# First attention: keys stacked in two steps, shorter fills; third attention: the shift read in PSUM

**Profile.** One profiled execution on the slowest core, in us unless ns is written; L12 is line 12 of the kernel. 1 busy time (PEld: TensorE's weight loads), 2 busy tenths in 40 slices (PEclk: granted clock), 3 DMA queues, 4 the chain that ended last, 5 costly groups with the idle time before them and its releaser, 6 DMA issues.

```text
span 345.2 us, 5737 instructions; the slowest of 8 cores (338.2 to 345.2 us)
## 1 busy us (share of the span) xinstructions
PE 292.1 (85%) x2199; PEld 176.4 (51%) x2199; DVE 216.7 (63%) x506; ACT 179.7 (52%) x368; POOL 115.1 (33%) x90
## 2 busy tenths in 40 slices
PE   0837877999998779989887889999869999988897
PEld 0533443666655435554643445444347555744696
DVE  5737873546327498698756555999889920335562
ACT  1550233566555504554664447999969950132362
POOL 6669172305693547223019497000000000010120
PEclk9995998999999989999998899999999999999999
DMA  6498595302200000000000000000000000591000
GB/s 150 130 217 134 149 331 214 112 27 73 60 2 0 19 2 0 2 2 2 4 2 0 0 0 2 0 0 1 1 2 0 2 0 0 143 368 63 0 4 6
DMA packets 10795, 19.17 MB, mean 56 GB/s; under 512 B 3079, under 2 KB 9523, under 8 KB 10256
## 3 DMA queue, kind: packets, MB, share of 16 engines
q1 hardware_dynamic: 10382, 17.62, 17.9%
q10 hardware_dynamic: 386, 1.19, 1.3%
HBM read 14.17 MB, written 0.05 MB: 41 GB/s over the span
## 4 chain that ended last, share of the span: by engine, by line
PE 49%; DVE 19%; ACT 12%; DMA 6%; SPq 6%; POOL 4%; issue 3%; DVEq 0%; ACTq 0%; POOLq 0%
PE psum L388 47%; ACT arena L1170 6%; DVE tops L1464 5%; DMA pack_layer<-in_layer 5%; DVE xn L1418 2%; SPq L1958 2%; POOL row_stat L1254 1%; SPq L1946 1%; SPq L1952 1%; POOL added L1303 1%; SPq L1977 1%; DMA pack_tokens<-in_tokens 1%; POOL rk L1313 1%; DVE queries L1494 1%; ACT arena L1182 1%
## 5 line engine op out<-in xcount | busy, mean ns | idle before, releaser
L1002 ACT ACTIVATE arena<-psum 121x800 f32<-121x800 f32 x40 | 33.5, 839 | 53.4 <-PE psum L388 53.3
L1254 POOL TENSOR_TENSOR row_stat<-row_stat,exponents 100x1 f32<-100x1 f32 x9 | 4.9, 546 | 134.2 <-DVE row_stat L1414 134.2
L388 PE MATMUL psum<-arena,queries 96*100 96x361 bf16 (+1 forms) x144 | 35.1, 343 | 11.1 <-DMA arena<-arena 6.7
L1459 DVE CUSTOM_DVE_ANT_0 mask_words<-psum,mask_words 100x722 bf16<-100x722 f32 x32 | 28.3, 907 | 22.9 <-PE psum L388 22.7
L388 PE MATMUL psum<-qeff,xkT 128*121 128x400 f32 (+2 forms) x104 | 36.7, 505 | 1.5 <-ACT arena L1170 1.1
L1170 ACT ACTIVATE arena<-psum,kbias,rk 121x100 f32<-121x100 f32 (+2 forms) x104 | 35.2, 446 | 4.8 <-PE psum L388 4.8
L388 PE MATMUL psum<-arena 121*9 121x100 f32 (+4 forms) x888 | 37.4, 252 | 0.0
L1313 POOL TENSOR_TENSOR rk<-n,exponents 121x16 f32<-121x16 f32 x12 | 35.1, 2929 | 1.0
L388 PE MATMUL psum<-arena,ctxn 121*128 121x400 f32 (+1 forms) x96 | 32.7, 500 | 3.0 <-ACT arena L1182 3.0
L388 PEld LDWEIGHTS psum<-arena 121*9 121x9 f32 (+4 forms) x888 | 25.7, 97 | 13.0 <-issue 8.1
L1464 DVE TENSOR_REDUCE tops<-psum 100x1 f32<-100x722 f32 x32 | 26.9, 902 | 7.6 <-PE psum L388 7.5
(11 more groups left out here) (384 smaller groups left out, 468.3 us busy)
## 6 DMA issues: line engine op xcount, KB each, us to landing
arena<-arena SPq DMA_DIRECT2D x24, 180.5 KB, 4.6
arena<-in_expert_W SPq DMA_DIRECT2D x2, 2048.0 KB, 13.6
pack_layer<-in_layer SPq DMA_DIRECT2D x1, 2757.0 KB, 22.6
pack_layer<-in_layer SPq DMA_DIRECT2D x1, 1810.5 KB, 17.8
ctxT<-in_ctxT SPq DMA_DIRECT2D x2, 361.0 KB, 5.4
pack_layer<-in_layer SPq DMA_DIRECT2D x1, 696.5 KB, 24.6
ctxn<-in_ctx SPq DMA_DIRECT2D x1, 665.5 KB
arena<-in_ctx SPq DMA_DIRECT2D x1, 665.5 KB
```

The costliest lines, as they stand in the source:

```text
L388: return pe.matmul(o, l, r, start=start, stop=stop, skip_group_check=True)
L1002: taken(act.activation(P3[0:CK, d % PROBS, :, :], slot(s, CK, GW), ACT.Exp))
L1254: pool.tensor_tensor(row_stat[0:T, 1:2], row_stat[0:T, 0:1], exponents[0:T, 0, 0:1], ALU.pow).then_inc(sem("deviation_inverted"), 1)
L1459: last = dve.tensor_tensor_reduce(masked[:, n % 2, :, :], slot(s, T, KQ), mask_rows[:, k0:k0 + 2 * KQ].rearrange("p (a k) -> p a k", a=2), ...
```

**Starting point.**

| what | before |
|---|---|
| median of 3 runs | 346.79 us |
| the profiled execution | 346.99 us |
| span of its slowest core (7) | 345.2 us |
| TensorE busy | 292.1 us (85%) |
| VectorE busy | 216.7 us (63%) |
| ScalarE busy | 179.7 us (52%) |
| GpSimd busy | 115.1 us (33%) |
| DMA moved | 19.17 MB |

**Computes.**

```python
# first: 16 heads of 8 numbers, keys and values from ctx, a mask of 100 x 1444
qh = _split_heads(q @ Wq.T + bq)
kh = _split_heads(k @ Wk.T + bk)
vh = _split_heads(v @ Wv.T + bv)
attn = jnp.einsum('bhqc,bhkc->bhqk', qh, kh) * SCALE
attn = jnp.where(mask == 0, -jnp.inf, attn)
attn = jax.nn.softmax(attn, axis=-1)
out = jnp.einsum('bhqk,bhkc->bhqc', attn, vh)
...
# third: 16 heads of 64 numbers; keys are the context rows and the 100 tokens (latents)
kv = jnp.concatenate([xn @ Wkv, ln @ Wkv], axis=1)
qn = rmsnorm(q, qn_g) * scale
kn = rmsnorm(k, kn_g)
sim = jnp.einsum('bhid,bhjd->bhij', qn, kn)
attn = jax.nn.softmax(sim.astype(jnp.float32), axis=-1).astype(sim.dtype)
out = jnp.einsum('bhij,bhjd->bhid', attn, v)
```

**Patch.** The weight columns of the first attention's keys are reordered on ScalarE (and the bias by a matmul of one column), so that the pairs of the first 8 heads stand in rows 0 to 63. Twelve transfers stack those for both halves of the keys, the mask for the keys is then loaded on SyncE's queue (it was on ScalarE's), and six more transfers stack the other pairs. GpSimd sets the ones beside the values alone, not the whole tile, fills the stacks' further rows pair by pair, and treats the mask in four pieces. The statistics of the context rows move to later steps. In the third attention the chunks go in the order 0 to 11 and the latent keys last, each subtraction reads the shift in PSUM, the copies of it to SBUF are gone, and the latent values are weighed ahead of chunk 11, where they were behind chunk 0.

The diff, with context lines cut:

```diff
@@ -115,7 +115,7 @@
     steps = attention_steps(layer)
-    later = {("exp", 0, 0): ("context_stats", 0), ("exp", 0, 2): ("context_stats", 1), ("exp", 3, 1): ("key_mask",),
+    later = {("exp", 0, 3): ("context_stats", 0), ("exp", 0, 5): ("context_stats", 1), ("exp", 3, 1): ("key_mask",),
              ("exp", 1, 1): ("keys1", 0), ("exp", 1, 2): ("affine",), ("exp", 1, 3): ("keys1", 1),
@@ -157,7 +157,7 @@
 COUNTED = DH + 1
-SHIFT_ORDER = (NCH, *range(NCH))
+VALUES_AFTER = NCH - 2
 PAIR_OF_ONES = 1.0 + 0x3F80 / 2 ** 23
@@ -285,11 +285,12 @@
         affine = sb("affine", [D, 2])
+        key_bias0 = sb("key_bias0", [D, 1])
         qk3 = sb("qk3", [D, D + 1])
...
         shares2 = sb("shares2", [T, H])
-        warm = sb("warm", [1, 2])
+        warm = sb("warm", [1, 3])
         in_pair = sb("in_pair", [STACK, 2])
@@ -372,6 +373,12 @@
+        def by_pair_half(columns):
+            return columns.rearrange("p (j a b) -> p a j b", j=2 * HD, a=2)
+        keys0_weights, pairs_halved = basis, slot_prep[:, 0:D]
         def bank(i, parts, cols):
@@ -421,7 +428,7 @@
                     k0 = (2 * half + i) * KQ
-                    m = mm(bank(s + i, D, KQ), W["ka1" if layer else "k0"], ctxT[:, k0:k0 + KQ])
+                    m = mm(bank(s + i, D, KQ), W["ka1"] if layer else keys0_weights[:, :], ctxT[:, k0:k0 + KQ])
                 m.then_inc(ring.full, 1)
@@ -467,7 +474,12 @@
-                            pe.wait_ge(sem("keys_stacked_%d_%d" % (layer, half)), 16 * 6)
+                            if layer:
+                                pe.wait_ge(sem("keys_stacked_1_%d" % half), 16 * 6)
+                            elif g < GROUPS // 2:
+                                pe.wait_ge(sem("early_keys_stacked_%d" % half), 16 * 6)
+                            else:
+                                pe.wait_ge(sem("late_keys_stacked"), 16 * 6)
                             ring.after_emptied(pe, ("stack", layer, g // 2))
@@ -611,10 +623,13 @@
             pe.wait_ge(sem("tokens_loaded"), 16)
+            pe.wait_ge(sem("keys_loaded"), 16)
+            pe.wait_ge(sem("pair_halves_placed"), 1)
+            pe.wait_ge(sem("accumulators_set"), 1)
+            mm(bank(7, D, 1), pairs_halved, W["bk0"]).then_inc(sem("key_bias_drawn"), 1)
             turn_tokens(0)
...
             project("query0", W["q0"])
-            pe.wait_ge(sem("keys_loaded"), 16)
             for half in range(2):
@@ -775,7 +790,7 @@
                 pe.wait_ge(sem("query_maxima_ready"), half + 1)
-                s = ring2.fill(pe, ("shift2", half), "act")
+                s = ring2.fill(pe, ("shift2", half), "dve")
                 for k in range(8):
@@ -790,15 +805,16 @@
                     if j % 2 == 0:
-                        pe.wait_ge(sem("probs2_ready"), 2 * (c + 1) + j // 2 + 1)
+                        pe.wait_ge(sem("probs2_ready"), 2 * c + j // 2 + 1)
                     m = mm(bank(4 + j, D, GW), ctxn[0:rows[c], c, :], S_all[0:rows[c], c, j * GW:(j + 1) * GW],
...
                         m.then_inc(sem("contexts_weighed"), 1)
-                if c == 0:
+                if c == VALUES_AFTER:
...
                     for half in range(2):
+                        pe.wait_ge(sem("probs2_ready"), 2 * NCH + half + 1)
                         value_slots.append(ring2.fill(pe, ("values2", half), "dve"))
@@ -935,9 +951,9 @@
-            def load_table(function):
-                act.activation(warm[0:1, 0:1], warm[0:1, 1:2], function)
+            def load_table(function, at=0):
+                act.activation(warm[0:1, at:at + 1], warm[0:1, 1:2], function)
@@ -1032,7 +1048,8 @@
                             for h in range(2):
-                                act.wait_ge(sem("keys_stacked_0_%d" % h), 16 * 6)
+                                act.wait_ge(sem("early_keys_stacked_%d" % h), 16 * 6)
+                            act.wait_ge(sem("late_keys_stacked"), 16 * 6)
                             act.wait_ge(sem("mask_rows_placed"), 1)
@@ -1050,20 +1067,26 @@
             load_table(ACT.Exp)
+            act.wait_ge(sem("tokens_loaded"), 16)
+            act.wait_ge(sem("keys_loaded"), 16)
+            halves = "p (a j b) -> p a j b"
+            act.copy(pairs_halved.rearrange(halves, a=2, b=4), by_pair_half(ident))
+            act.copy(keys0_weights[:, :].rearrange(halves, a=2, b=4), by_pair_half(W["k0"])
+                     ).then_inc(sem("pair_halves_placed"), 1)
             copy_tokens(0)
             act.dma_start(mask_rows_in, A["mask_rows"]).then_inc(sem("mask_rows_loaded"), 16)
-            act.dma_start(mask_keys_in[0:CK, :, :], A["mask_keys"]).then_inc(sem("mask_keys_loaded"), 16)
             act.wait_ge(sem("identb_loaded"), 16)
...
+            act.wait_ge(sem("key_bias_set"), 1)
             for half in range(2):
...
                 act.activation(kparts[:, 0, k0:k1].rearrange("p (a k) -> p a k", a=2), slot(s, D, KQ), ACT.Identity,
-                               bias=W["bk0"][:, 0:1]).then_inc(sem("keys0_part0"), 1)
+                               bias=key_bias0[:, 0:1]).then_inc(sem("keys0_part0"), 1)
                 act.wait_ge(sem("keys0_rest"), half + 1)
@@ -1174,18 +1197,13 @@
             load_table(ACT.Exp)
-            for k, c in enumerate(SHIFT_ORDER):
+            for c in range(NCH + 1):
                 for half in range(2):
-                    act.wait_ge(sem("scores_shifted"), 2 * k + half + 1)
+                    act.wait_ge(sem("scores_shifted"), 2 * c + half + 1)
                     cols = slice(half * 2 * GW, (half + 1) * 2 * GW)
...
                     act.activation(scores, scores, ACT.Exp).then_inc(sem("probs2_ready"), 1)
-                    if k == 0:
-                        s = ring2.take(act, ("shift2", half), "act")
-                        act.copy(mB[:, cols].rearrange("p (a k) -> p a k", a=2), slot(s, 128, GW)
-                                 ).then_inc(ring2.emptied["act"], 1)
-            load_table(ACT.Gelu)
+            load_table(ACT.Gelu, 2)
             act.wait_ge(sem("contexts_weighed"), 1)
@@ -1261,24 +1279,33 @@
             invert_deviation()
-            pool.memset(Vo.rearrange("p s c h d -> p (s c h d)"), 1.0)
-            pool.memset(own_Vo.rearrange("p h d -> p (h d)"), 1.0).then_inc(sem("value_ones_set"), 1)
+            pool.memset(Vo.rearrange("p s c h d -> p (s c h) d")[:, :, HD], 1.0)
+            pool.memset(own_Vo[:, :, HD], 1.0).then_inc(sem("value_ones_set"), 1)
+            def fill(words, rows, value):
+                pieces = words[STACK:rows, :].rearrange("p (h k) -> p h k", h=H // 2)
+                for pair in range(H // 2):
+                    i = pool.memset(pieces[:, pair, :], value)
+                i.then_inc(sem("shift_ones_placed"), 1)
             pool.wait_ge(sem("value_ones_set"), 1)
-            pool.memset(stack_words[0][STACK:STACK + SHIFT_ROWS, :], PAIR_OF_ONES).then_inc(sem("shift_ones_placed"), 1)
+            pool.wait_ge(sem("keys0_part2"), 2)
+            fill(stack_words[0], STACK + SHIFT_ROWS, PAIR_OF_ONES)
             pool.wait_ge(sem("shift_ones_placed"), 1)
             pool.wait_ge(sem("mask_keys_loaded"), 16)
-            pool.tensor_scalar(mask_keys[0:CK, :, :], mask_keys_in[0:CK, :, :], 0, OFF, ALU.is_equal, ALU.mult
-                               ).then_inc(sem("mask_keys_placed"), 1)
+            for c in range(0, NCH, 3):
+                i = pool.tensor_scalar(mask_keys[0:CK, c:c + 3, :], mask_keys_in[0:CK, c:c + 3, :], 0, OFF,
+                                       ALU.is_equal, ALU.mult)
+            i.then_inc(sem("mask_keys_placed"), 1)
             pool.wait_ge(sem("mask_keys_placed"), 1)
...
-                pool.memset(words[STACK:rows, :], value).then_inc(sem("shift_ones_placed"), 1)
+                fill(words, rows, value)
                 pool.wait_ge(sem("shift_ones_placed"), k + 2)
@@ -1634,6 +1661,8 @@
             normalise_tokens()
+            dve.wait_ge(sem("key_bias_drawn"), 1)
+            dve.tensor_copy(key_bias0[:, :], bank(7, D, 1)).then_inc(sem("key_bias_set"), 1)
             split_queries("query0", W["bq0"], 0)
@@ -1643,9 +1672,11 @@
                 dve.wait_ge(sem("keys0_part0"), half + 1)
+                if half == 0:
+                    dve.wait_ge(sem("key_bias_set"), 1)
                 s = ring.take(dve, ("keys0", half), "dve")
                 pair = "p (a k) -> p a k"
-                i = dve.scalar_tensor_tensor(out=rest0[:, k0:k1].rearrange(pair, a=2), in0=slot(s, D, KQ), scalar=W["bk0"],
+                i = dve.scalar_tensor_tensor(out=rest0[:, k0:k1].rearrange(pair, a=2), in0=slot(s, D, KQ), scalar=key_bias0[:, :],
                                              in1=kparts[:, 0, k0:k1].rearrange(pair, a=2), op0=ALU.add, op1=ALU.subtract)
@@ -1810,19 +1841,19 @@
-            for k, c in enumerate(SHIFT_ORDER):
+            for c in range(NCH + 1):
                 r = rows[c]
...
                     cols = slice(half * 2 * GW, (half + 1) * 2 * GW)
```

(28 more changed lines are left out.)

**Predicted.** The prediction took SyncE's queue and the landing of layer 1's weights to bound the head, and TensorE the third attention's loop. Its terms, 2.5 + 3.1 = 5.6 us off 346.8, gave 341.2 us, 8 times in 10 between 337.5 and 345.

**Outcome.** Change in run time: +2.6%.

The kernel after takes 356.07 us, the median of 4 runs (354.09 to 358.31), against 347.14 us before; the ratio is 1.0264, with a 95% interval of 1.0177 to 1.0351. It is slower; whether by more than 2%, the interval leaves open.

What follows compares the result with a forecast made beforehand.

Steps and rivals of the forecast that it cites:

- the landing of the weights was put 2.5 us earlier, and the end was to see only that from the head: Head: SyncE's queue leaves the stacking near 21 us, so layer 1's weights land 2.5 us earlier; the end gains only that.
- The path to the end does not run through the maxima.: First attention: the chain follows SyncE's queue, which waits 17.82 us for layer 1's weights, landing at 55.5 us.
- The fill beside the normalisation goes, the maxima begin some 7 us earlier.: Head: short GpSimd fills take about 2.8 us off VectorE's 3.12 us normalisation; with later stalls gone, maxima begin 7 us earlier.
- The third attention's weighing starts 3.1 us earlier and the end keeps it.: Third attention: chunk 0's exponential comes first, TensorE weighs 3.1 us earlier; as the loop's slowest engine it passes that on.
- The strongest other way: Head: mask and late stacks push the weights' landing 3 to 4 us later, TensorE's clock drops; 347.5 us, no chance given.

**Why the prediction was wrong.**

Forecast were 341.2 us and a gain; measured were 356.07 us and a loss of 2.6%. The mechanism that decided the time was not in the prediction.

**Main cause.** The key mask's last chunk, 113 elements of one byte, is loaded by one of the 16 DMA engines. In the changed kernel one to four cores, never both of a neighbouring pair (0 and 1, 2 and 3, and so on), reach these elements when weights are already streaming. On the slowest core they took from 43.6 to 61.1 us, where seven of the eight cores of the kernel before needed 0.7 to 1.3 us; that engine's share of layer 1's weights stands behind them, and TensorE waited 14.1 us for it. With the 113 bytes left out the kernel took 340.19 us (0.9872 of before). With the same bytes as transfers of 112 and 1, and the weights issued as late as on the slowest core, the longest wait was 1.4 us and the one run in which all cores kept their clock took 339.67 us.

**The step that failed: the landing of the weights was put 2.5 us earlier, and the end was to see only that from the head.** The landing came 10.2 us later on the slowest core (65.7 us against 55.5), 12.7 us from the forecast. A smaller part of it, 3.5 us, is the late issue (41.20 us against 37.66). SyncE's queue left the stacking of the keys at 25.6 us, not near 21: the stacking began 2.7 us earlier (11.33 against 14.06) and not 4, and the 19 issues took 14.3 us where 0.6 us each would be 11.4, as the third part of the first half was made only behind the mask rows, for which VectorE waited until 14.4 us. But weights issued still later, at 47.6 us with the key mask cut into 113 rows by 12 and 8 by 11, landed within 10 us. The larger part is the landing itself, 24.5 us from issue instead of 17.8. It was taken as a fixed time behind the issue; it is the landing of the slowest of 16 engines (120 of the 128 packets had ended at 51.1 us). The 17.8 us that the prediction took over were already such a case: in the kernel before, only its slowest core had them, and the other seven landed the same weights in 9.4 to 12.4 us.

**The rest of the loss goes with the clock.** With as many matmuls (1,469), from the landing to the last maximum of the third attention the slowest core needed 197.9 us, at a mean granted clock of 0.94, against 193.9 us at 0.97 before. TensorE had stood still from 51.7 us, and 0.50 was granted from 57 to 69 us, past the landing. So 10.2 us of later landing and 4.0 us behind it, less the 3.0 us that the third attention gained, make 11.2 of the 11.3 us by which that core's span grew (356.5 against 345.2).

**"The path to the end does not run through the maxima."** Wrong for seven of eight cores. I read it from the slowest core's chain; before, only that core waited for the weights. On the others the head set the time, and it did gain: core 0 copies the second keys at 50.36 us against 54.09 before. In the end the quick cores took 333.0 to 335.9 us.

**"The fill beside the normalisation goes, the maxima begin some 7 us earlier."** Right in kind: 3.12 us became 0.80, the maxima begin at 19.15 us instead of 25.12, 6.0 us earlier. But only about 3.5 us of it reached the exponentials (33.66 us against 37.20), since the mask for the keys, now behind the stacks in the queue, came late; with it back on ScalarE's queue they began 3.1 us earlier on core 0.

**"The third attention's weighing starts 3.1 us earlier and the end keeps it."** Right: 44.0 us from the last maximum to its end, against 47.0. With that part of the change alone the kernel took 0.9878 of before (0.9831 to 0.9926), which is 4.2 us.

**The strongest other way** named the right stage, the landing of layer 1 pushed back by the queue, and the lowered clock behind the wait, but sized them at 3 to 4 us and 347.5 us. It had no straggling engine in it.

What stays open: why neighbours drift apart, and how far it is the neighbour's stream, and how far the core's own on its other engines, that slows the single bytes. In the profiles of the kernel after and of the one with the mask for the keys back on ScalarE's queue, every core that waited over 5 us for the weights was the later one of its pair, and issued them 1.3 to 2.9 us behind its neighbour; this was seen, not tried. Whether moving the mask for the keys alone brings a lagging core in some runs is open too: in one run of that kernel one core took 353.2 us, and no trace of it is there. The Trainium skill, page "HBM Reference", section "Specifications (TRN2)", states that the two cores of a pair share one domain's bandwidth; a lag of the later core would fit that, and no run here isolates it.

**What to carry to other kernels.**

Read the spans of all cores before the chain of one: a path that holds on the slowest core may be absent on seven others. Compare a transfer's time from issue to landing on all cores, too: 17.8 us on one and 9.4 to 12.4 on seven showed the straggler in the kernel before. A transfer lands when its slowest engine is done, so look for what sits on one engine ahead of it, however few bytes; here a DMA share of 0.06 while 1.85 MB were awaited was such an engine. Cut odd row counts so that they spread (112 and 1, not 113), and keep one-byte transfers away from the time in which weights stream and from the queue's critical head alike.

**What was not expected of the hardware.**

- One-byte packets of 113-row transfers followed each other 5.9 ns apart where nothing hindered them (113 in 0.66 us in the kernel before, 1,356 in 8.0 us with the key mask cut as 113 by 12). On the slowest core of the kernel after, with the neighbour's and the own weights streaming, the last 113 needed 17.5 us, 0.16 us each.
- A transfer of 113 rows by 12 bytes kept SyncE's queue 12.4 us together with its small companion, where 121 by 11 and 113 by 1 kept it 5.3 us.
